# Graph attention kernel: node numbers, unspread logits and logarithms of totals moved to PSUM, masks copied in two parts

**Trace summary.** The page is one execution under the profiler, slowest core; times in us unless marked ns, Lnnn a source line. Parts: engine busy times, 40 slices in busy tenths (PEclk is TensorE's granted clock), DMA queues, the critical chain, the costliest instruction groups (busy, mean ns, idle before and its releaser), DMA issues.

```text
span 1129.4 us, 18831 instructions
## 1 busy us (share of the span) xinstructions
PE 874.6 (77%) x5180; PEld 780.1 (69%) x5180; DVE 999.8 (89%) x1855; ACT 535.6 (47%) x979; POOL 772.0 (68%) x856
## 2 busy tenths in 40 slices
PE   9944587788869867877786877798778868888686
PEld 4523476677768757776685876797678757878586
DVE  2665888998989988999899989998999999999996
ACT  4634544455445644544554544554544444444412
POOL 0047777777777777777777777777777777777720
PEclk9966555566555665556656665555655555555555
DMA  8987677566666666666676566756666656555500
GB/s 317 381 270 215 182 206 202 169 188 202 177 188 184 178 198 185 191 173 175 199 195 182 170 183 189 194 162 180 192 193 178 174 163 194 170 161 170 159 11 13
DMA packets 121375, 209.25 MB, mean 185 GB/s; under 512 B 22845, under 2 KB 79546, under 8 KB 121166
## 3 DMA queue, kind: packets, MB, share of 16 engines
q0 software_dynamic: 37632, 102.81, 32.2%
q1 hardware_dynamic: 82626, 102.94, 29.8%
q10 hardware_dynamic: 1008, 2.25, 0.6%
HBM read 176.92 MB, written 30.99 MB: 184 GB/s over the span
## 4 chain that ended last, share of the span: by engine, by line
DVE 41%; issue 25%; PE 19%; DMA 6%; POOL 4%; DVEq 2%; ACT 1%; SPq 0%; ACTq 0%; POOLq 0%
PE pp L1813 6%; DVE LW L1278 6%; DVE pool L1340 5%; DVE pool L1369 5%; DVE av L647 5%; DMA ring<-KVtab,kvi 5%; POOL ring L1653 4%; PE pp L1761 4%; DVE pool L1244 3%; DVE pool L1266 3%; PE pp L1798 3%; PE pp L555 3%; DVE Tt L1256 3%; DVE Yt L1326 3%; DVE ohn L631 2%
## 5 line engine op out<-in xcount | busy, mean ns | idle before, releaser
L1653 POOL DMA_INDIRECT ring<-KVtab,kvi x784 | 759.9, 969 | 305.6 <-issue 228.4
L1761 PE MATMUL pp<-qwin,pool 128*128 128x128 bf16 x2352 | 265.8, 295 | 99.0 <-issue 58.1
L1761 PEld LDWEIGHTS pp<-qwin,pool 128*128 128x128 bf16 x2352 | 243.4, 144 | 129.3 <-issue 121.1
L1813 PE MATMUL pp<-ohn,av 128*128 128x32 f32 x1464 | 303.7, 376 | 5.6 <-DVE av L647 5.4
L1813 PEld LDWEIGHTS pp<-ohn,av 128*128 128x128 f32 x1464 | 300.3, 308 | 7.0 <-DVE av L647 7.0
L867 ACT ACTIVATE pool<-rkb,npid 128x512 bf16<-128x512 bf16 x196 | 139.7, 713 | 111.3 <-DMA rkb<-Ktab 104.3
L1798 PEld LDWEIGHTS pp<-sel,pool 120*128 120x128 f32 (+1 forms) x536 | 130.0, 325 | 63.7 <-issue 63.2
L1266 DVE TENSOR_TENSOR pool<-pp,ring 128x512 f32<-128x512 f32 x196 | 132.9, 678 | 40.2 <-DMA ring<-KVtab,kvi 21.8
L1798 PE MATMUL pp<-sel,pool 120*128 120x24 f32 (+1 forms) x536 | 129.8, 391 | 48.9 <-DVE av L647 44.2
L871 ACT ACTIVATE pool<-pool,one 128x512 bf16<-128x512 bf16 x196 | 141.4, 722 | 6.4
L1278 DVE TENSOR_REDUCE LW<-pool 128x32 f32<-128x512 f32 x196 | 132.5, 676 | 0.2
(11 more groups left out here) (130 smaller groups left out, 843.8 us busy)
## 6 DMA issues: line engine op xcount, KB each, us to landing
rkb<-Ktab SPq DMA_DIRECT2D x196, 128.0 KB
mk<-Mtab SPq DMA_DIRECT2D x201, 100.2 KB
qwin<-Qfast SPq DMA_DIRECT2D x196, 96.0 KB
KVtab<-pool SPq DMA_DIRECT2D x25, 640.0 KB, 5.7
ring<-KVtab,kvi POOLq DMA_INDIRECT x784
Qfast<-pool SPq DMA_DIRECT2D x21, 480.0 KB, 3.3
Qfast<-ring SPq DMA_DIRECT2D x4, 480.0 KB, 7.2
xs<-in_x_b SPq DMA_DIRECT2D x5, 320.0 KB, 4.8
```

Source lines behind the costliest of these rows:

```text
L1653: e.indirect_dma_start(kv[:, home(m), j, :], None, KV, bass.IndirectOffsetOnAxis(kvi[:, 4 * q + j:4 * q + j + 1], 0)).then_inc(kv_in[m % 6 ...
L1761: last = e.matmul(pp[2 + m % 2][:, j * C:(j + 1) * C], ohr[:, m % OR, j * C:(j + 1) * C], qwin[:, m % 2, k * C:(k + 1) * C], start=(k == 0 ...
L1813: last = e.matmul(sums_at(f), weighed_at(f)[:, j, :], hot_at(f)[:, j, :], start=(j == 0), stop=(j == 3))
```

**Timings so far.**

- median of 3 runs: 1126.67 us (1124.33 to 1127.43)
- the profiled execution: 1131.1 us, its span 1129.4 us
- VectorE (DVE) busy: 999.8 us (89%)
- TensorE (PE) busy: 874.6 us (77%)
- GpSimd (POOL) busy: 772.0 us (68%), with 228.4 us of issue before its gathers
- ScalarE (ACT) busy: 535.6 us (47%)
- idle time of VectorE at L1266 that a gather ended: 21.8 us
- GpSimd's first wait, for the setup: 64.1 us
- chain that ended last: DVE 41%, issue 25%, PE 19%, DMA 6%, POOL 4%

**Task.**

```python
x_src = node_embeddings[src]; x_dst = node_embeddings[dst]
for r in range(R):                                    # R = 5
    mask = edge_types == r
    q = jnp.einsum('eh,khd->ekd', x_dst, W_Q[r])
    k = jnp.einsum('eh,khd->ekd', x_src, W_K[r])
    v = jnp.einsum('eh,khd->ekd', x_src, W_V[r])
    logits = (q * k).sum(-1) / scale + attn_bias[r][None, :]
    masked_logits = jnp.where(mask[:, None], logits, NEG)
    max_v = jnp.maximum(segment_max(masked_logits, dst), NEG)
    exp_l = jnp.where(mask[:, None], jnp.exp(masked_logits - max_v[dst]), 0.0)
    attn = exp_l / (segment_sum(exp_l, dst)[dst] + 1e-12)
    out = out + segment_sum(attn[:, :, None] * v, dst)
out = out.reshape(n, 128) @ out_proj_w.T + out_proj_b
h = layernorm(out + node_embeddings) * ln_gamma + ln_beta
result = layernorm(x + h)                             # no scale or shift
```

**Patch.** Three operands of VectorE move from SBUF into the PSUM tensor `LT`: the node numbers 0 to 31 that `mark_nodes` compares with (`node32`, which ScalarE copies once), the logits before they are spread by type (`LW`), and the logarithm that `norm_sum` adds (`logs`, for turns 0 to 62). `LT` spans three banks; `logs` takes the first, where the transposed logits stand, and `LW` and `node32` the third, where the masks end. So waits are added: the logarithm waits until the transposed logits were read, the next transposes wait for `norm_sum`, and ScalarE's copy of the masks is split in two, of which the second waits until VectorE has spread the logits, while VectorE waits for both before it goes on with the next step. On TensorE the transposes of a turn move behind the adding-up by node and `make_q`. At the end, `project(19)` waits for two more semaphores.

```diff
@@ -33,6 +33,7 @@
 MR = 3
 
 PUT_M = range(1, 64)
+LOGS = 63
 PF = 3
 POOL = 12000
 COUNT = 21
@@ -157,7 +158,7 @@
     ("n0f", 1), ("n0m", 3), ("kbm", 1), ("v1", 1), ("v2", 1), ("v3", 1), ("v3r", 1), ("wqs", 1), ("negb", 1),
     ("kvi", 1), ("keyf", 1), ("reln", 1), ("ohl", NQ + 2 - EARLY_HOT), ("pen0", 1), ("pen1", 1), ("pen2", 1), ("sel", 1), ("pen", 1),
     ("v6", 1), ("v7", 1), ("v67", 1), ("tot", 1), ("tot1", 1), ("totr", 1), ("flag", 1),
-    ("npid", 1), ("one", 1), ("eps", 1), ("tiny", 1), ("LW", 1), ("LX", 1), ("clamp", 1), ("aggT", 1), ("beb2", 1),
+    ("npid", 1), ("one", 1), ("eps", 1), ("tiny", 1), ("LX", 1), ("clamp", 1), ("aggT", 1), ("beb2", 1),
     ("eq0 0", 1), ("eb 0", 1), ("eh 0", 1), ("er 0", 1), ("em 0", 1), ("el 0", 1),
     ("eq0 1", 1), ("eb 1", 1), ("eh 1", 1), ("er 1", 1), ("em 1", 1), ("el 1", 1),
     ("eq0 2", 1), ("eb 2", 1), ("eh 2", 1), ("er 2", 1), ("em 2", 1), ("el 2", 1),
@@ -374,6 +375,12 @@
         pp += [LT[:, 0:512], LT[:, 512:1024], ps("pp6", [128, 512]), LT[:, 1024:1536]]
 
         put = LT[0:GH, 512:1536].bitcast(BF16).rearrange("p (e k) -> p e k", k=2)
+
+
+        LW = LT[:, 1184:1472].rearrange("p (i j g h) -> p i j g h", i=3, j=4, g=G)
+        node32 = LT[:, 1472:1504]
+
+        logs = LT[0:GH, 0:512]
 
 
         early = Region(pool[:, :])
@@ -475,7 +482,6 @@
         xqT = sb("xqT", [128, 2, C])
         ohn = sb("ohn", [128, AR, 4, 32])
         ohl = sb("ohl", [128, NQ + 2 - EARLY_HOT, 4, 32])
-        LW = sb("LW", [128, 3, 4, G, H])
         LX = sb("LX", [128, 4, G, H])
         LM = sb("LM", [128, 2, 4 * G, R, H])
         npid = sb("npid", [128, 1])
@@ -516,7 +522,7 @@
         q_expanded, q_times_k, logit = sem("q_expanded"), sem("q_times_k"), sem("logit")
 
         mask_in, spread_out, kept, turned = sems("mask_in", MR), sem("spread_out"), sem("kept"), sem("turned")
-        masks_put, carried = sem("masks_put"), sem("carried")
+        masks_put, carried, node32_put = sem("masks_put"), sem("carried"), sem("node32_put")
         run_max, full_max, below, exped = sem("run_max"), sem("full_max"), sem("below"), sem("exped")
         run_sum, full_sum, logged, normed, weight = (
             sem("run_sum"), sem("full_sum"), sem("logged"), sem("normed"), sem("weight"))
@@ -625,11 +631,11 @@
         def hot_at(f):
             return ohn[:, f % AR, :, :] if f < EARLY_HOT else ohl[:, f - EARLY_HOT, :, :]
 
-        def mark_nodes(e, f):
+        def mark_nodes(e, f, numbers):
 
             q = quad_of(FRONT[f])
             return e.tensor_tensor(hot_at(f), reln[:, 4 * q:4 * q + 4, None].broadcast_to([128, 4, 32]),
-                                   io32[:, None, :].broadcast_to([128, 4, 32]), ALU.is_equal)
+                                   numbers[:, None, :].broadcast_to([128, 4, 32]), ALU.is_equal)
 
         def weighed_at(f):
 
@@ -897,13 +903,23 @@
 
                 e.wait_ge(mask_in[i % MR], 48 * (i // MR + 1))
                 e.wait_ge(full_sum, TOTAL[i - 1])
-                e.activation(LT[0:GH, 512:1152], mk[:, i % MR, 1:641, :].rearrange("p e k -> p (e k)").bitcast(F32),
-                             ACT.Copy).then_inc(masks_put, 1)
+                for lo, hi in ((0, 512), (512, 640)):
+                    if lo:
+
+                        e.wait_ge(spread_out, i + 1)
+                    e.activation(LT[0:GH, 512 + lo:512 + hi],
+                                 mk[:, i % MR, 1 + lo:1 + hi, :].rearrange("p e k -> p (e k)").bitcast(F32),
+                                 ACT.Copy).then_inc(masks_put, 1)
 
             def log_total(i):
                 lo, hi = reach(i, "weigh")
                 e.wait_ge(full_sum, TOTAL[i])
-                e.activation(Tt[:, 0:hi - lo], Tt[:, 0:hi - lo], ACT.Ln, bias=tiny[0:GH, 0:1]).then_inc(logged, 1)
+                to = Tt[:, 0:hi - lo]
+                if i < LOGS:
+                    e.wait_ge(below, SHIFT[i])
+                    e.wait_ge(carried, i + 1)
+                    to = logs[:, 0:hi - lo]
+                e.activation(to, Tt[:, 0:hi - lo], ACT.Ln, bias=tiny[0:GH, 0:1]).then_inc(logged, 1)
 
             def exp_weigh(i):
                 lo, hi = reach(i, "weigh")
@@ -929,6 +945,10 @@
             e.preload_act_table_set("natural_log_exp_and_others")
             keys(0)
             keys(1)
+
+            early_made(e)
+            e.wait_ge(pset, PSET["io32"])
+            e.activation(node32, io32[:, :], ACT.Copy).then_inc(node32_put, 1)
             for s in range(END):
                 if s + 2 < NQ:
                     keys(s + 2)
@@ -1026,7 +1046,7 @@
             e.wait_ge(vset, VSET["reln"])
             e.wait_ge(pset, PSET["io32"])
             for f in range(EARLY_HOT, NQ + 2):
-                mark_nodes(e, f).then_inc(vset, 1)
+                mark_nodes(e, f, io32).then_inc(vset, 1)
 
             e.wait_ge(pset, PSET["io5"])
             e.memset(pen[:, NW, :, :, :], 0.0).then_inc(vset, 1)
@@ -1062,7 +1082,6 @@
             e.memset(one[:, :], 1.0).then_inc(vset, 1)
             e.memset(epst[:, :], EPS).then_inc(vset, 1)
             e.memset(tiny[:, :], 1e-12).then_inc(vset, 1)
-            e.memset(LW[:, :, :, :, :], 0.0).then_inc(vset, 1)
             e.memset(LX[:, :, :, :], 0.0).then_inc(vset, 1)
             e.wait_ge(clamp_in, G * 16)
             e.tensor_scalar(clamp[:, :], clamp[:, :], -1.0, NEG, ALU.mult, ALU.add).then_inc(vset, 1)
@@ -1275,13 +1294,15 @@
                     e.wait_ge(spread_out, i - 2)
                 if i == 3:
                     e.wait_ge(kept, 1)
+                if m == 0:
+                    e.wait_ge(node32_put, 1)
                 e.tensor_reduce(LW[:, i % 3, :, g, :], prod[:, :].rearrange("p (j h d) -> p j h d", j=4, d=D),
                                 AX.X, ALU.add).then_inc(logit, 1)
 
             def one_hot(f):
                 if f >= AR:
                     e.wait_ge(collected, f - AR + 1)
-                mark_nodes(e, f).then_inc(nodes, 1)
+                mark_nodes(e, f, node32).then_inc(nodes, 1)
 
             def by_type(i, w, n):
 
@@ -1322,8 +1343,9 @@
                 e.wait_ge(logged, i + 1)
                 if i >= 1:
                     e.wait_ge(weight, WEIGH[i - 1])
+                ln = logs if i < LOGS else Tt
                 for a, b in norm_runs(i):
-                    e.tensor_tensor(Yt[:, a - base:b - base], at_ring(Xb, i, a, b, 64), Tt[:, a - base:b - base],
+                    e.tensor_tensor(Yt[:, a - base:b - base], at_ring(Xb, i, a, b, 64), ln[:, a - base:b - base],
                                     ALU.add).then_inc(normed, 1)
 
             def forward(i):
@@ -1346,7 +1368,7 @@
                 base = reach(i, "backward")[0]
                 e.wait_ge(run_max, FORWARD[i])
                 if i in PUT_M:
-                    e.wait_ge(masks_put, i)
+                    e.wait_ge(masks_put, 2 * i)
                 if i >= 1:
                     e.wait_ge(below, SHIFT[i - 1])
                 for k, (a, b) in enumerate(backward_runs(i)):
@@ -1421,6 +1443,9 @@
                 if s in X_ADD:
                     bias(X_ADD[s])
                 times_key(s)
+                if s - 1 in plan.total and plan.total[s - 1] + 1 in PUT_M:
+
+                    e.wait_ge(masks_put, 2 * plan.total[s - 1] + 2)
                 if s - 1 in plan.turn:
                     forward(plan.turn[s - 1])
                     backward(plan.turn[s - 1])
@@ -1770,6 +1795,7 @@
                 if i >= 1:
                     e.wait_ge(below, SHIFT[min(i, LASTW) - 1])
                     e.wait_ge(carried, min(i, LASTW))
+                    e.wait_ge(normed, NORM[min(i, LOGS) - 1])
                 if i > LASTW:
                     e.wait_ge(full_sum, TOTAL[PUT_M[-1]])
                 for j in range(4):
@@ -1841,8 +1867,6 @@
             queries(0)
             for s in range(END):
                 queries(s + 1)
-                if s in plan.turn:
-                    turn(plan.turn[s], 128)
                 if s % 3 == 1 and added_until(s):
 
                     e.wait_ge(added, added_until(s))
@@ -1855,6 +1879,8 @@
                 n, part = divmod(s, QSTEPS)
                 if part < 6 and n < len(LATER_Q):
                     make_q(n, part)
+                if s in plan.turn:
+                    turn(plan.turn[s], 128)
                 for i in plan.back.get(s, []):
                     back(i)
 
@@ -1883,6 +1909,8 @@
             collect(191)
             e.wait_ge(added, 189)
             e.wait_ge(full_sum, TOTAL[63])
+            e.wait_ge(spread_out, NW + 1)
+            e.wait_ge(nodes, EARLY_HOT)
             project(19)
             e.wait_ge(added, 192)
             e.wait_ge(below, SHIFT[LASTW])
```

**After the run.** New time over old: 1.009, so slower.

The changed kernel took 1137.58 us (median of 10 runs, 1134.41 to 1141.06), against 1127.11 us (median of 10, 1124.33 to 1128.7) before: ratio 1.009, 95% interval 1.0075 to 1.0106. It is slower by 10.5 us. The profiled execution took 1132.7 us, near the fast end of its runs, with a span of 1130.8 us. That of the kernel before took 1131.1 us, so the two profiles lie much closer together than the two medians: what follows shows which waits moved, and does not have to add up to 10.5 us.

The account below looks back on a forecast made before the run. The prediction took GpSimd, nearly full with issuing gathers, to set the pace, VectorE having a few per cent to spare. It summed 1126.7 - 18 (stretches gone) + 5 (later transposes) to about 1114 us, range 1105 to 1126 us.

Parts of the forecast that it names:

- both terms: Gain of about 18 us on GpSimd from unstretched gathers; loss of 5 us from later transposes on TensorE.
- The later transposes cost 5 us, mostly inside VectorE's slack: TensorE's transposes behind a query-table piece: forward scan half a microsecond later in some of 64 turns, put at 5 us.
- The gathers lose their stretches: GpSimd's gathers beside VectorE's spreading and logarithm addition: stretches, 23 ns a gather on the mean, go with operands in PSUM.
- This is worth 18 us: GpSimd's gathers: 23 ns saved each over 784 gathers, so GpSimd ends up to about 18 us earlier.
- The tail behind the last gather stays as it is: Work after GpSimd's last gather: unchanged in length, ending up to 18 us earlier along with GpSimd.
- The wait for the addition: TensorE's transposes wait for VectorE's addition of the logarithm; counted within the 5 us of loss.
- the masks in two parts: ScalarE's split copy of the masks: said to lie off the path, with no cost in the sum.
- The strongest way to the other side: VectorE sets the pace, later transposes cost 0.5 us or more every turn: about 1135 us; slower given 0.11.

**Why the prediction was wrong.**

**The forecast and its sign.** A gain of about 1% was forecast, 1114 us with 1126 as the upper bound; the kernel took 1137.58 us against 1127.11, slower by 0.9%. The mechanism of the gain was right, and the loss had been named, but both terms were mis-sized.

**Main cause of the slowdown: the transposes of a turn stand behind a piece of the query tables on TensorE.** TensorE takes its instructions in order. The piece waits for ScalarE to empty its PSUM bank, and ScalarE does that only behind the exponentials of the weights and two one-hot operations of 0.7 us each; the transposes wait with it, and VectorE's forward scan waits for them: 16.0 us in 24 turns in the profile after, against 0.7 us in the profile before. With the transposes moved ahead of the piece and nothing else altered the changed kernel took 1119.93 us; with the old order restored in full, 1120.98 us, and the wait fell to 1.2 us. The new order alone, put into the kernel before, took 1135.96 us against 1127.63. With the new order kept, but ScalarE emptying the piece's bank ahead of the one-hot operations, the kernel took 1122.84 us. A slower TensorE clock is not the cause: its mean granted clock was 0.566 of full speed in the profile after and 0.583 before, but with the old order and the logarithm back in SBUF it was 0.563, and that kernel took 1121.54 us.

**"The later transposes cost 5 us, mostly inside VectorE's slack": the step that failed.** On the changed kernel the order costs 1137.6 - 1121.0 = 16.6 us, on the kernel before 8.3 us, and with the logarithm left in SBUF 13.0 us; why it costs more with more operands moved was not isolated. The estimate timed one turn, with a short piece of 0.3 us, and put it at 0.5 us; its own terms (604.05 + 0.3 + 1.1 against 605.13 us) give 0.3 us, and the trace after has 0.31 us in that very turn. But the next turn has a piece with matmuls of 2.02 us in all, and loses 1.98 us; four such waits make half of the 16.0 us. The other error was the slack. VectorE takes its instructions in order too and is 88% busy, so by the waits in the code what it loses at the scan delays its multiplication of the next quad, TensorE's queries behind that, and GpSimd, which issues a quad's gathers only once the queries of the quad three before are spread. GpSimd's waits for those query matmuls rose from 7.7 to 26.6 us: 18.9 us, more than the 15.2 us that its gathers became shorter (759.9 to 744.7 us). From the first gather to the end of the last it took 1001.5 us before, 1002.6 us after, and 990.7 us in the changed kernel with the old order, where these waits are 10.5 us.

**"The gathers lose their stretches": right, with the example misread.** The mean gather between 300 and 1000 us fell from 968 to 947 ns. The example was a gather of 1.65 us, the longest of all 784, said to run beside the spreading by type and the addition of the logarithm. The addition began only 0.1 us before its end; the stretch lay beside a layer-norm operation (L1393) and the spreading (L1288). More telling are the gathers beside the spreading alone. Three cases from the trace of the kernel before:

```profile
696.13 0.34 DVE L1393 SCALAR_TENSOR_TENSOR hb<-hb,sd,xs 128x128 f32<-128x128 f32 x1
696.20 1.65 POOL L1653 DMA_INDIRECT ring<-KVtab,kvi  x1 [0.30 <-issue]
...
599.84 0.66 DVE L1288 TENSOR_TENSOR LM<-LW,pen 128x480 f32<-128x480 f32 x1
599.89 1.43 POOL L1653 DMA_INDIRECT ring<-KVtab,kvi  x1 [0.30 <-issue]
...
756.58 0.95 POOL L1653 DMA_INDIRECT ring<-KVtab,kvi  x1 [0.30 <-issue]
756.88 0.66 DVE L1288 TENSOR_TENSOR LM<-LW,pen 128x480 f32<-128x480 f32 x1
```

What began first decides. Where the spreading or the addition had begun 0.04 to 0.41 us before the gather, 28 of 30 gathers took 1.09 to 1.46 us. (In the other two, near ties of 0.04 us, the gather kept 0.95 us and the spreading took 0.73 instead of 0.66 us.) Where one of them began 0.15 to 0.75 us into the gather, 59 of 60 gathers took 0.94 to 0.98 us; the 60th is the example, ahead of which the layer-norm operation had begun. After the change, the 46 gathers that began 0.04 to 0.41 us behind the spreading or the addition all took 0.94 to 0.95 us. This agrees with the Trainium skill, "SBUF — State Buffer", section "SBUF: two separate sides", by which a VectorE operation with two SBUF inputs and a GpSimd operation that reads SBUF exclude each other from a shared port pair, and whichever starts first has it for its whole instruction.

**"This is worth 18 us": too much.** With the old order the changed kernel gains 1127.6 - 1121.0 = 6.6 us. There the gathers are 12.0 us shorter in all (747.9 against 759.9), since the mean over all 784 fell to 954 ns and not to 945: stretches in the setup and beside the layer norms, whose operands were not moved, were counted as gain too. Of the 12.0 us, 2.8 us go to longer waits for query matmuls (7.7 to 10.5 us). The forecast took GpSimd as the only pace-setter; it is not. With the logarithm left in SBUF as well as the old order, the gathers were shorter by only 5.7 us (754.2 us), and the kernel took 1121.54 us, the same within the intervals. So shortening the gathers by a further 6.3 us bought nothing that can be measured. Which dependence takes over there was not isolated and stays open; VectorE's own in-order chain, 89% busy, is the likely one.

**"The tail behind the last gather stays as it is": not quite.** From the end of the last gather to the end of the span it took 60.2 us before and 62.7 us after. In the kernels with the logarithm in SBUF it was 60.0 to 60.5 us, in those with the logarithm in PSUM 61.3 to about 63 us, one profile of each. So the logarithm's new place seems to cost 1 to 3 us there; which of its waits does it was not isolated.

**The wait for the addition, and the masks in two parts.** The first was judged as part of the loss, the second as free. With the old order and the wait kept the forward scan waits 1.2 us, so this wait by itself costs nothing that shows at the scan; with the new order, removing it moved the kernel from a ratio of 1.009 to 1.0072 against before, with overlapping intervals. With split masks, logits and node numbers in PSUM, the old order and no such wait the kernel was 0.5% faster than before, so these parts cost less than they gain.

**The strongest way to the other side** was named as this mechanism, 0.5 us in every turn, and about 1135 us; it came at 1137.58, as 24 waits of 0.2 to 2.0 us. It deserved far more than one chance in nine: VectorE was 89% busy in the profile before, and long pieces of the query tables stood in its trace beside the short one that was timed.

**What to carry to other kernels.**

An engine takes its instructions in order, so when one is moved, ask what the neighbour it now stands behind waits for, in the worst step of the cycle and not in the one that happens to be on the screen: here a piece off the critical path, waiting for ScalarE, held up one that VectorE needed next. When two engines are both nearly full, a gain on one can vanish in a new wait on the other: here 12 us of shorter gathers were worth 6.6 us with the old order, and shorter gathers were worth nothing with the new one. A change of many parts should be split at the order of instructions: one swap of neighbours turned 0.9% of loss into 0.6% of gain.

**What the runs showed of the hardware.**

For the operations moved here, an operand in PSUM hardly changes VectorE's own time: the addition of the logarithm went from 685 to 679 ns at 512 columns, the spreading by type from 663 to 656 ns, the comparison of node numbers from 272 to 266 ns (means between 300 and 1000 us), and the sum by head, which now writes to PSUM, from 676 to 684 ns. What such an operand changes is the neighbour. Before, a gather that GpSimd began just behind the spreading or the addition took up to 1.46 us, and ended about 0.82 us after that operation did; after, such gathers took 0.95 us. A gather that had begun 0.15 us or more ahead of them took 0.94 to 0.98 us before as well.
